# Cross attentions with 128-row key blocks, operands laid out by way of DRAM, three buffers and a longer opening

### Which function is being tuned?

```python
q = heads(tgt @ Wq + bq) / sqrt(8)      # 16 heads, 8 wide
k = heads(memory @ Wk + bk)
v = heads(memory @ Wv + bv)
scores = einsum('bhqd,bhkd->bhqk', q, k)
scores = where(mask, -1e18, scores)     # first layer only
ctx = einsum('bhqk,bhkd->bhqd', softmax(scores), v)
x = layernorm(x + ctx @ Wo + bo)
```

### Which lines change?

Queries and keys get all 128 rows. `qt` now holds, for each g of four, four heads j in row groups of 32; `kt` holds for each head its own 24 rows and zeros elsewhere, side by side in columns, so that one matmul with 128 rows and 512 columns makes the scores of four heads. A unit is now the four heads of one g. Turned scores take a 128-row block of `kt` per head, `sel` gets 128 rows a head (512 KB instead of 128), and subtraction and turned product are issued one after the other instead of alternating. The parts of queries and keys (three planes: high, low and a copy of one) are written to DRAM, waited for, and read back: one write and 4 reads for queries, one write and 12 reads for keys, 18 DMAs a quad instead of 24. `qt`, `kt`, `vh`, `vl` and `xin` have three buffers instead of two. The five pieces and the layout are issued 9 steps earlier (the first step is -34 instead of -25), the weights are split within the steps, and the waits for zeros and ones move behind the first pieces. GpSimd keeps all low parts of the exponentials, as before.

```diff
-    NREL = 24
+    NREL = 16
+    NB = 3
-        qt, kt = many(2, "qt", [P, HU, WIDTH], F16), many(2, "kt", [P, HU, WIDTH], F16)
+        qt = many(NB, "qt", [P, UNITS, WIDTH], F16)
+        kt = many(NB, "kt", [P, UNITS, QUAD, HU, S], F16)
...
-            return [(p, i) for p, lag in ((XT, -25), (Q, -22), (CT, -19), (K, -16), (V, -13))
+            return [(p, i) for p, lag in ((XT, -34), (Q, -31), (CT, -28), (K, -25), (V, -22))
...
-            def lay(q, piece, to, parts):
+            def lay(q, piece, to, frm, room):
                 sp.wait_ge(s_lo, NPRJ * q + piece + 1)
-                late(sp, s_T, 4 * UNITS * (q - 1))
-                for r, frm in enumerate(parts):
-                    for j in range(UNITS):
-                        sp.dma_start(to[q % 2][32 * j + DH * r:32 * j + DH * r + DH].rearrange("d g t -> d (g t)"),
-                                     frm[32 * j:32 * j + 32]).then_inc(s_qk[q % 2], 16)
+                if q:
+                    sp.wait_ge(s_qk[(q - 1) % NB], 16 * NREL * ((q - 1) // NB + 1))
+                sp.dma_start(room.rearrange("r n t -> n r t"), frm[:]).then_inc(s_room, 16)
+                if q < NB:
+                    sp.wait_ge(s_zero, 2 * q + 2)
+                late(sp, s_T, 4 * UNITS * (q - NB + 1))
+                sp.wait_ge(s_room, 16 * (2 * q + (1 if piece == Q else 2)))
+                for j in range(HU):
+                    rows, heads = slice(32 * j, 32 * j + 32), to[q % NB][32 * j:32 * j + 3 * DH]
+                    if piece == Q:
+                        sp.dma_start(heads.rearrange("p g t -> p (g t)"),
+                                     room[:, rows, :].rearrange("r (d g) t -> r d (g t)", g=UNITS))\
+                          .then_inc(s_qk[q % NB], 16)
+                        continue
+                    for r in range(3):
+                        sp.dma_start(to[q % NB][32 * j + DH * r:32 * j + DH * r + DH, :, :, j, :]
+                                     .rearrange("p g b t -> p (g b) t"),
+                                     room[r, rows, :].rearrange("(d g) (b t) -> d (g b) t", g=UNITS, b=QUAD))\
+                          .then_inc(s_qk[q % NB], 16)
...
-                q = at(s, -18, 16, NQUAD)
+                q = at(s, -27, 16, NQUAD)
-                    lay(q, Q, qt, (qnh, qnh, qnl))
+                    lay(q, Q, qt, qn, qroom)
-                q = at(s, -14, 16, NQUAD)
+                q = at(s, -23, 16, NQUAD)
-                    lay(q, K, kt, (knh, knl, knh))
+                    lay(q, K, kt, kn, kroom)
-                q = at(s, -34, 16, NQUAD)
+                q = at(s, -42, 16, NQUAD)
...
-                for g in range(HU):
-                    for t in range(2):
-                        rows = slice(32 * (2 * a + t), 32 * (2 * a + t) + 32)
-                        mm = nc.tensor.matmul(scp[:, 512 * t + P * g:512 * t + P * g + P], qt[q % 2][rows, g, cols],
-                                              kt[q % 2][rows, g, cols], start=not masked and g == 0, stop=True,
-                                              skip_group_check=True)
+                for t in range(2):
+                    g = 2 * a + t
+                    mm = nc.tensor.matmul(scp[:, 512 * t:512 * t + 512], qt[q % NB][:, g, cols],
+                                          kt[q % NB][:, g, b, :, :].rearrange("p j t -> p (j t)"),
+                                          start=not masked, stop=True, skip_group_check=True)
...
+                for j in range(HU):
+                    nc.tensor.matmul(stp[u % 3][:, j * P:(j + 1) * P], kt[q % NB][:, g, b, j, :], qt[q % NB][:, g, cols],
+                                     start=not masked and j == 0, stop=False, skip_group_check=True)
...
+                for j in range(HU):
+                    mm = nc.tensor.matmul(stp[u % 3][:, j * P:(j + 1) * P], sel[:, g, j, :], maxT[r % 2][:], start=False,
+                                          stop=True, skip_group_check=True)
...
-                        late(act, s_qk[1 - q % 2], 16 * NREL * ((q + 1) // 2))
+                        late(act, s_room, 16 * 2 * q)
...
-            for i in range(2):
-                nc.gpsimd.memset(qt[i][:].rearrange("p g t -> p (g t)"), 0.0).then_inc(s_zero, 1)
-                nc.gpsimd.memset(kt[i][:].rearrange("p g t -> p (g t)"), 0.0).then_inc(s_zero, 1)
+            for i in range(NB):
+                nc.gpsimd.memset(qt[i][:].rearrange("p g t -> p (g t)").bitcast(F32), 0.0).then_inc(s_zero, 1)
+                nc.gpsimd.memset(kt[i][:].rearrange("p g b j t -> p (g b j t)").bitcast(F32), 0.0).then_inc(s_zero, 1)
...
-                        late(dve, s_qk[1 - q % 2], 16 * NREL * ((q + 1) // 2))
-                        high, low, c = (qnh, qnl, 0) if p == Q else (knh, knl, 1)
-                        nc.vector.scalar_tensor_tensor(out=low[:], in0=prj[:], scalar=bias[:, c:c + 1], in1=high[:],
-                                                       op0=ALU.add, op1=ALU.subtract).then_inc(s_lo, 1)
+                        late(dve, s_room, 16 * 2 * q)
+                        parts, low, c = (qn, 2, 0) if p == Q else (kn, 1, 1)
+                        nc.vector.tensor_copy(parts[:, 3 - low, :], parts[:, 0, :])
+                        nc.vector.scalar_tensor_tensor(out=parts[:, low, :], in0=prj[:], scalar=bias[:, c:c + 1],
+                                                       in1=parts[:, 0, :], op0=ALU.add, op1=ALU.subtract)\
+                            .then_inc(s_lo, 1)
```

More of the change, by code:

```diff
@@ L931, in _ @@
                     load_ctx(q)
-                    if masked:
-                        load_mask(q)
+                q = at(s, -20, 16, NQUAD)
+                if q and masked:
+                    load_mask(q)
                 q = at(s, 34, 16, NQUAD)
@@ L960, in project @@
                 if p == XT or p == CT:
[L961 to L962 removed]
+                    if p == XT:
+                        t = xin[q % NB]
+                        pe.wait_ge(s_xin[q % NB], 16 * (q // NB + 1))
+                    else:
+                        t = cin[q % 2]
+                        pe.wait_ge(s_cin[q % 2], 16 * (q // 2 + 1))
                     for b in range(QUAD):
@@ L1028, in _ @@
                     nc.tensor.matmul(msc[:, 0:D], vbias_b[:], stage["o"][:], start=True, stop=True).then_inc(s_obp, 1)
[L1029 to L1032, removed]
-                    if prod:
-                        out, lhs, rhs, first = prod
-                        nc.tensor.matmul(out, lhs, rhs, start=first, stop=False, skip_group_check=True)
-                    if minus:
-                        out, lhs, rhs = minus
-                        mm = nc.tensor.matmul(out, lhs, rhs, start=False, stop=True, skip_group_check=True)
-                if u1 is not None:
-                    mm.then_inc(s_T, 1)
+                u = at(s, -1, 1, NU)
+                if u is not None:
+                    subtract_max(u)
+                u = at(s, -2, 1, NU)
+                if u is not None:
+                    turned_scores(u)
                 u = at(s, 2, 1, NU)
                 if u is not None:
-                    r, j = divmod(u, UNITS)
+                    r, g = divmod(u, UNITS)
                     q, b = divmod(r, QUAD)
-                    if j == 0:
+                    if g == 0:
                         late(pe, s_att, r)
@@ L1049, in _ @@
                     pe.wait_ge(s_pl, u + 1)
-                    for g in range(HU):
-                        h = HU * j + g
-                        a, l = ph[u % 4][:, g * P:(g + 1) * P], pl[u % 4][:, g * P:(g + 1) * P]
-                        mm = three(avp[:, h * DV:h * DV + DV], a, l, vh[q % 2][:, b, h, :], vl[q % 2][:, b, h, :],
+                    for j in range(HU):
+                        h = UNITS * j + g
+                        a, l = ph[u % 4][:, j * P:(j + 1) * P], pl[u % 4][:, j * P:(j + 1) * P]
+                        mm = three(avp[:, h * DV:h * DV + DV], a, l, vh[q % NB][:, b, h, :], vl[q % NB][:, b, h, :],
                                    True, True)
@@ L1080, in _ @@
         def _(act):
-            for n in names:
-                act.wait_ge(s_w[n], 16)
-                nc.scalar.copy(wh[n][:], stage[n][:]).then_inc(s_wh, 1)
             act.wait_ge(s_const, 48)
             for s in steps:
+                for n, at_step in zip(names, (FIRST, FIRST + 1, FIRST + 4, FIRST + 5)):
+                    if s == at_step:
+                        act.wait_ge(s_w[n], 16)
+                        nc.scalar.copy(wh[n][:], stage[n][:]).then_inc(s_wh, 1)
                 r = at(s, -2, UNITS, B)
@@ L1106, in _ @@
                     elif p == V:
-                        late(act, s_av, 4 * UNITS * (q - 1))
-                        nc.scalar.copy(vh[q % 2][:, :, :, 0:DH], prj[:].rearrange("p (b h d) -> p b h d", b=QUAD, d=DH))\
+                        late(act, s_av, 4 * UNITS * (q - NB + 1))
```

(9 more changed lines are left out.)

88 lines of the change are left out of this document (43 added, 45 removed).

### What does the profiler show before the change?

The page is one execution under the profiler, slowest core; times in us unless marked ns, Lnnn a source line. Parts: engine busy times, 40 slices in busy tenths (PEclk is TensorE's granted clock), DMA queues, the critical chain, the costliest instruction groups (busy, mean ns, idle before and its releaser), DMA issues. The chain is left out here.

```text
span 2091.2 us, 45631 instructions
## 1 busy us (share of the span) xinstructions
PE 1488.2 (71%) x17428; PEld 1001.5 (48%) x17428; DVE 1248.5 (60%) x2931; ACT 800.6 (38%) x1668; POOL 1008.7 (48%) x1132
## 2 busy tenths in 40 slices
PE   4799999999999939999964218891052899953370
PEld 1366666666666724455533107781041666642260
DVE  4688898888988624456638114453453577746354
ACT  2344444444444414566631103330031677742230
POOL 3665474553745024566754740006712577762416
PEclk9999999999999955569855559996575555555695
DMA  3000000000000010111115212222222111124322
GB/s 93 1 9 4 11 9 4 10 4 11 10 5 4 7 54 29 45 47 48 40 30 165 101 43 57 60 67 56 65 72 71 51 42 57 50 79 155 105 67 73
DMA packets 141816, 99.76 MB, mean 48 GB/s; under 512 B 21283, under 2 KB 129101, under 8 KB 141476
## 3 DMA queue, kind: packets, MB, share of 16 engines
q1 hardware_dynamic: 135460, 84.64, 13.7%
q0 software_dynamic: 6144, 12.22, 1.9%
HBM read 50.99 MB, written 33.55 MB: 40 GB/s over the span
## 5 line engine op out<-in xcount | busy, mean ns | idle before, releaser
L1132 POOL TENSOR_TENSOR cross_pl<-cross_pf,cross_ph 128x512 f16<-128x512 f32 x256 | 291.3, 1155 | 35.7 <-ACT cross_pf L1101 27.7
L1188 DVE TENSOR_REDUCE cross_negmax<-cross_scores 128x8 f32<-128x1024 f32 x128 | 156.6, 1224 | 144.8 <-PE cross_scores L991 143.8
L639 POOL TENSOR_TENSOR own_full<-own_rot 128x512 f32<-128x512 f32 x128 | 162.6, 1270 | 159.4 <-DVE own_rot L714 149.7
L1626 POOL DMA_INDIRECT mix_got<-results,mix_fetch x96 | 94.5, 984 | 283.8 <-DMA results<-mix_yo 256.5
L1100 ACT ACTIVATE cross_ph<-cross_scoresT 128x512 f16<-128x512 f32 x256 | 154.4, 603 | 50.6 <-PE cross_scoresT L1038 46.5
L631 POOL TENSOR_TENSOR own_qkl<-own_full,own_qkh 128x512 f16<-128x512 f32 x128 | 157.7, 1234 | 0.0
L1101 ACT ACTIVATE cross_pf<-cross_scoresT 128x512 f32<-128x512 f32 x256 | 154.7, 604 | 0.0
L1035 PE MATMUL cross_scoresT<-cross_qt,cross_kt 32*128 32x128 f16 x1024 | 143.2, 285 | 0.1
L1038 PE MATMUL cross_scoresT<-cross_maxT,cross_sel 32*128 32x128 bf16 x1024 | 142.4, 281 | 0.0
L553 ACT CAST own_qkh<-own_full 128x512 f16<-128x512 f32 x128 | 79.1, 618 | 158.1 <-POOL own_full L639 156.3
L575 ACT ACTIVATE own_ph<-own_scoresT 128x512 f16<-128x512 f32 x128 | 76.5, 598 | 147.3 <-PE own_scoresT L491 147.3
(11 more groups left out here) (332 smaller groups left out, 5382.8 us busy)
## 6 DMA issues: line engine op xcount, KB each, us to landing
mix_stage<-in_mix_w SPq DMA_DIRECT2D x48, 256.0 KB
slots<-mix_blank SPq DMA_DIRECT2D x14, 512.0 KB, 6.1
mix_xg<-slots SPq DMA_DIRECT2D x56, 128.0 KB
results<-mix_yo SPq DMA_DIRECT2D x56, 128.0 KB, 1.8
cross_xin<-after SPq DMA_DIRECT2D x16, 256.0 KB, 2.9
cross_cin<-in_ctx SPq DMA_DIRECT2D x16, 256.0 KB, 3.6
cross_qt<-cross_qnh SPq DMA_DIRECT2D x128, 32.0 KB
cross_kt<-cross_knh SPq DMA_DIRECT2D x128, 32.0 KB
```

Source lines behind the costliest of these rows:

```text
L639: nc.gpsimd.tensor_tensor(full[g % 2][:], rot[g % 2][0][:], rot[g % 2][1][:], ALU.add)\
L1132: nc.gpsimd.tensor_tensor(pl[u % 4][:], pf[u % 3][:], ph[u % 4][:], ALU.subtract).then_inc(s_pl, 1)
L1188: nc.vector.tensor_reduce(negmax[rr % 2][:, 2 * a:2 * a + 2, :].rearrange("p u g -> p (u g)"), scp[:].rearrange("p (h t) -> p h t", t=P), ...
```

### What were the times without the change?

| | us |
|---|---|
| median of 3 runs | 2098.66 |
| lowest and highest | 2093.4, 2109.3 |
| profiled execution | 2093.04 |
| its span, first to last instruction | 2091.2 |
| mean granted TensorE clock in it | 0.756 |

### What was predicted before the run?

PE was taken to pace both cross-pass stretches at about half its clock. From 2093.0 us, -59 (first stretch), -28 (second) and -4 (openings) gave 2002, stated as 2003 us with the runs' spread; range 1970 to 2050.

### Did it help?

Change in run time: -3.6%.

The changed kernel takes 2023.6 us (median of three runs, 2021.1 to 2028.6) against 2098.7: a ratio of 0.964, with a 95% interval of 0.957 to 0.970. Forecast were 2003 us and a range of 1970 to 2050. Its profiled execution took 2028.56 us, with a span of 2026.7.

The account below looks back on a forecast made before the run.

Parts of the forecast that it names:

- The clock: Both cross passes' stretches of 128 units: with all matmuls over 128 rows, 2.4 GHz except in their openings.
- the prediction's own sign: Both stretches of units: the prediction is wrong if the granted clock falls within a stretch.
- The last rival: Both stretches: the clock stays at 1.2 GHz, units take 3.12 and 2.24 us, whole time 2266 us; chance 0.06.
- Pace of the units: Stretches of 128 units: 1.75 us a unit in the first pass, 1.55 in the second; -59 and -28 us.
- the chain of maxima: Rival: POOL waits as long as now for row maxima, units take 1.88 and 1.65 us, 2032 us; chance 0.14.
- the bound of 1.65 us a unit: Second pass, slow bound: 226 us less 15 us of waits for keys, over 128 units; a stretch of 211 us.
- Laying, three buffers, an earlier start: Laying queries and keys by way of DRAM: 22 us a quad with the last landing; no scores wait for keys.
- 2 x 2.9: Laying of a quad: 2.9 us for each of two writes to DRAM, within a sum of 19 us.
- Opening: From first load to first scores, 34.3 us before in the second pass: -2 us a pass, both -4 (-8 to +18).
- the prediction's own last sign: Start of each cross pass: the prediction is wrong if the first scores come later than 35 us into it.
- The zeroing: On POOL, 16 to 60 KB a partition: 13.5 us if it goes by elements, 27 us by bytes.
- the laying's 0.08: Rival, chance 0.08: the laying becomes the bound, some 30 us a quad, 240 us a pass, whole time 2060 us.

Follow-up runs that it names:

- e1: The kernel before with useless 128-row matmuls of zeros, 512 columns each, added to its second cross pass: 2144.8 us.
- e2: The kernel before with the same number of useless 512-column matmuls, but of 32 rows each, added to its second cross pass: 2252.3 us.
- e6: The changed kernel with half the low parts left out, GpSimd subtracting 256 of each unit's 512 columns: 2011.6 us.

### Why was the prediction right, and where it was not?

**The clock**: right, and e1 and e2 show that the rows decide it there. It fell three times within the two stretches, briefly (0.99 and 0.98 in the mean), which by the prediction's own sign should not have been. The last rival falls with it. **Pace of the units**: right; 1.75 and 1.55 us a unit were taken, 1.74 and 1.54 came, and the chain of maxima did not keep its pace (38.8 us of waits became 20.1). Part of that was luck in the reasons: the first stretch was put down to PE alone, and e6 shows 11 us of it to hang on GpSimd as well. And the earlier trace rows was misread: of the 15.2 us of waits for keys, 8.3 lie ahead of the stretch, so the bound of 1.65 us a unit should have been (226 - 7) / 128 = 1.71.

**Laying, three buffers, an earlier start**: right in the stretches, where no wait of scores for keys came back. But "Queued behind the two waits on SP are the loads of x and context of the next quad (needed 20 steps later)" is the step that failed. x is used 8 steps after its load is issued, not 20. In a stretch that is some 12 us, and enough but for one wait of 1.4 us; in the opening a step is as short as what it waits for, and PE stood 6.03 us. The term "2 x 2.9" for the two writes was mis-sized too: 2.5 and 6.6 us, since the second lands behind reads on three engines.

**Opening**: wrong, and by the prediction's own last sign: the first scores came 36.8 and 35.1 us into a pass, later than 35. Forecast were -2 us a pass, measured +3.8 and +7.9, together 15.7 us worse, most of the 20.6 between 2003 and the measured median; the rest is less than the scatter of the unchanged stages. The zeroing did as said: 4096 elements of 4 bytes took 3.56 us, so it goes by elements, and nobody waited for its end.

**Rows of 32 in pairs**: by the Trainium skill, TensorE: Matmul & The Clock Gate, Part 3, matmuls of different row groups run together. That holds in the earlier trace rows. But a pair at 1.2 GHz cost 0.11 us, and so do two single matmuls at 2.4: these matmuls lost nothing, and all others gained the higher clock.

**The chances** hold a slip: half of the laying's 0.08 is 0.04, so "faster by over 1%" was 0.90, and the rest 0.10 instead of 0.08.

### What carries over to other kernels?

Before tuning a stretch by instruction counts, read the granted clock in it: a PE that is busy all the time can run at half speed because of the shape of its matmuls, and the shape that gives up running two matmuls at once can be the faster one. Then keep PE from standing, since in e1 the clock fell around its waits too. A queue's order is to be checked at the opening as well as in the steady state, since lags counted in steps shrink to nothing where the steps are empty. And a small strided DMA can hold up a large one behind it: look at the engines' share while it runs alone.

### What did the runs show of the hardware?

*TensorE's clock.* In e2 PE was busy 364.86 of 365 us, mostly with 32-row matmuls, and the clock stayed at 1.2 GHz. In e1, with the same added columns over 128 rows, it was 0.90 in the mean, and fell to 0.50 around five waits of PE. The Trainium skill, TensorE: Matmul & The Clock Gate, Part 1, has the clock follow how busy PE has been. e1's waits fit that; e2 differs, where busy time as the profile counts it did not decide.

*VectorE beside GpSimd.* In the second stretch of the changed kernel VectorE's copy of a query part and its last step of the layer norm, both from SBUF to SBUF, took 759 and 850 ns; in e6, where each of GpSimd's operations is little over half as long, 285 and 487. The reductions, which read PSUM, stayed at 1.22 us. Of the changed kernel's 64 last steps, 56 began while one of GpSimd's subtractions for low parts ran and ended 81 to 108 ns after it; the other 8 took 339 to 346 ns. The copy of a key part, of the same shape, never met one of these subtractions and took 276 ns in the same stretch. Rows of the changed kernel, then of e6 (line, shape, count, busy us, mean ns, idle before):

```profile
L1207 DVE TENSOR_REDUCE cross_negmax<-cross_scores 128x8 f32<-128x1024 f32 x61 | 74.4, 1219 | 27.4 <-PE cross_scores L1012 26.7
L1238 DVE TENSOR_SCALAR cross_xout<-cross_ysum,cross_mv,cross_rstd 128x128 f32<-128x128 f32 x26 | 22.1, 850 | 13.2 <-POOL cross_rstd L1179 13.2
...
L1255 DVE COPY cross_qn<-cross_qn 128x512 f16<-128x512 f16 x6 | 4.6, 759 | 0.2 <-ACT cross_qn L1131 0.2
```

```profile
L1209 DVE TENSOR_REDUCE cross_negmax<-cross_scores 128x8 f32<-128x1024 f32 x61 | 74.6, 1222 | 27.9 <-PE cross_scores L1012 27.7
L1240 DVE TENSOR_SCALAR cross_xout<-cross_ysum,cross_mv,cross_rstd 128x128 f32<-128x128 f32 x26 | 12.7, 487 | 7.0 <-POOL cross_rstd L1181 7.0
...
L1257 DVE COPY cross_qn<-cross_qn 128x512 f16<-128x512 f16 x6 | 1.7, 285 | 0.2 <-ACT cross_qn L1131 0.2
```

In sum VectorE's busy time in that stretch fell from 153.83 to 142.91 us, with the same work. The Trainium skill, SBUF — State Buffer, "SBUF: two separate sides", has one pair of ports that the two engines share, and whoever comes second waits; these rows agree.
